# Strassen's scheme for the key and value projections of a four-layer kernel, with the query projection kept

### Which function is being tuned?

```python
def proj(x, W, bias):
    y = x @ W.T + bias
    y = y.reshape(b, s, H, dk, M)
    return jnp.transpose(y, (0, 2, 1, 3, 4))
qh = proj(q, Wq, bq)      # q = layernorm(x)
kh = proj(k, Wk, bk)      # k = v = ctx_4096
vh = proj(v, Wv, bv)
def interfere(x):
    return x + 0.1 * amp[0] * jnp.einsum('bhsdi,hij->bhsdj', x, interference)
qh, kh, vh = (interfere(qh), interfere(kh), interfere(vh))
scores = jnp.einsum('bhqdm,bhkdm->bhqkm', qh, kh) / math.sqrt(dk)
...
```

### What does the change do?

The stage of keys and values is written anew. It has eight phases of 512 tokens, four for the keys and four for the values. In a phase weight and context are cut in 2 x 2 blocks (512 outputs x 512 features, 512 features x 256 tokens), and the four blocks of the result are made from seven products of blocks in place of eight, in the form with shared sums (S1 to S4 of the weight, T1 to T4 of the context). A key product is 48 matmuls of 256 moving columns, a value product 24 of 512. Partial results stay in PSUM: ScalarE or VectorE copies a bank pair to another one, and TensorE goes on summing there. The sums of weights are made once for each weight, those of the context in each phase. The keys' results are stored through six buffers; k0 in memory is ordered [tile, j, row] in place of [tile, row, j]. Six rows of Wk and the first four context blocks are loaded in the query stage (before: four rows and four tiles).

```diff
 def project_q(nc, e):
...
-            for r in range(RAW):
-                sp.dma_start(e.raw[:, r, :], e.i["Wk0"][r * P:(r + 1) * P, :]).then_inc(e.wk_loaded[r], 16)
+            for r in range(6):
+                rows = e.raw[:, r, :] if r < 4 else e.raw_more[:, r - 4, :]
+                sp.dma_start(rows, e.i["Wk0"][r * P:(r + 1) * P, :]).then_inc(e.wk_loaded[r], 16)
...
-                    for t in range(4):
-                        sp.dma_start(e.cin[:, t], e.i["ctxT"].rearrange("(c p) t -> p c t", p=P)[:, :, t * P:(t + 1) * P]
-                                     ).then_inc(e.c_in, 16)
+                    for k, i in enumerate((0, 1, 3, 5)):
+                        part = slice(k // 2 * 2 * P, (k // 2 + 1) * 2 * P)
+                        sp.dma_start(e.first_blocks[:, k], e.i["ctxT"].rearrange("(c p) t -> p c t", p=P)[
+                            :, 4 * (k % 2):4 * (k % 2) + 4, part]).then_inc(e.block_in[i], 16)
...
 def project_kv(nc, e):
...
+    PHASES, WEIGHTS = 8, 2
+    RING, HI_RING, COLS = 10, 3, 2 * P
...
+        bank_of = {0: zb, 1: zb, 2: wb, 3: zb, 4: xb, 5: wb, 6: xb}
...
+                    for part, buf in enumerate(bufs):
+                        rows = keys[buf][:].rearrange("p b o t -> p b (o t)")
+                        for j, r in K_ROWS:
+                            if j % 2 == 1 - part:
+                                r = slice(4 * r.start, 4 * r.stop)
+                                to = e.k0[first:first + 2, j].rearrange("b r (p h x) -> (r p) b h x", p=4, h=2)[r, :, oh, :]
+                                sp.dma_start(to, rows[r]).then_inc(stored[buf], 16)
...
+            def combine(n, which):
+                o = {k: source(7 * n + k) for k in range(7)}
+                if which == "T3":
...
+                    if n == 0:
+                        for k in range(2):
+                            dve.wait_ge(e.q_out[k], e.q_total)
+                    dve.tensor_tensor(o[4][:], o[5][:], o[3][:], ALU.subtract).then_inc(combined["T3"], 1)
+                if which == "T2":
...
+                    dve.tensor_tensor(o[2][:], o[4][:], o[0][:], ALU.add).then_inc(combined["T2"], 1)
...
+            def second_weight(w, h):
...
+                dve.tensor_tensor(weight_half(to, h), weight_half(a, h), weight_half(b, h), ALU.subtract).then_inc(weight_set["S2"], 1)
...
+                if i == 0 and keyed(n):
+                    act.wait_ge(mm, product_done(7 * n, h))
+                    if n:
+                        act.wait_ge(c12, 2 * n - 1 + h)
+                    for q in qs:
+                        a = act.activation(bank_block(wb, q), bank_block(zb, q), ACT.Identity, bias=first_bias(n, q))
+                    a.then_inc(copied_a, 1)
...
+            def product(n, i, h):
+                m = 7 * n + i
+                pair = bank_of[i]
+                if h == 0:
+                    pe.wait_ge(lo_done, m + 1)
+                if n % 4 == 0:
+                    pe.wait_ge(w_lo, split_done(weight(n), i, h if keyed(n) else 1))
+                if i == 0 and n:
+                    pe.wait_ge(p5_out, 2 * n - 1 + h)
+                if i == 1:
+                    pe.wait_ge(copied_a, 2 * n + h + 1)
+                if i == 3:
+                    pe.wait_ge(c11_lo, 2 * n + h + 1)
+                if i == 4:
+                    pe.wait_ge(copied_b, 2 * n + h + 1)
+                if i == 6:
+                    pe.wait_ge(c22, 2 * n + h + 1)
+                opens = i in (0, 3)
+                if keyed(n):
+                    for q in (2 * h, 2 * h + 1):
+                        to = pair[:, h, (q % 2) * COLS:(q % 2 + 1) * COLS]
+                        for c in range(4):
+                            for x, y in ((0, 0), (0, 1), (1, 0)):
+                                a = pe.matmul(to, (whi, wlo)[x][i][:, c, q * P:(q + 1) * P],
+                                              (chi[m % HI_RING], low(m))[y][:, c, :], start=opens and q % 2 == c == x == y == 0,
+                                              stop=c == 3 and x == 1, skip_group_check=True)
+                else:
+                    for c in range(4):
+                        for y, x in ((0, 0), (0, 1), (1, 0)):
+                            a = pe.matmul(pair[:, h, :], (chi[m % HI_RING], low(m))[y][:, c, h * P:(h + 1) * P],
+                                          (whi, wlo)[x][i][:, c, :], start=opens and c == x == y == 0,
+                                          stop=c == 3 and y == 1, skip_group_check=True)
+                a.then_inc(mm, 1)
...
 def ffn0_project1(nc, e):
...
+            act.wait_ge(e.x1_out[1], 16 * (B // 2) + START)
             w.split_hi(act, 0)
             w.split_hi(act, 1)
             turned_hi(0, 0, 0)
-            act.wait_ge(e.x1_out[1], 16 * (B // 2) + START)
```

More of the change, by code:

```diff
@@ L51 @@
 START = 32
-TOP = 229248
 def done(t):
@@ L296, in project_q @@
         mm = sem("q_mm"); qhi = sem("q_qhi"); qlo = sem("q_qlo")
-        e.wk_loaded = [later(e, nc, f"wk_loaded{r}") for r in range(RAW)]
+        e.wk_loaded = [later(e, nc, f"wk_loaded{r}") for r in range(6)]
         q_out = e.q_out = [later(e, nc, f"q_q_out{s}") for s in range(2)]
@@ L565, in _, with fill_at, buffers, pieces @@
                     turn(TURN_AT[n] + 1)
+QUADS = ("C11", "C22", "C12", "C21")
 def project_kv(nc, e):
[L570 to L574, removed]
+    PHASES, WEIGHTS = 8, 2
+    RING, HI_RING, COLS = 10, 3, 2 * P
+    LO_AT, HI_AT, SRC_AT = 75904, 133248, 190592
+    SPLITS = ((0, 0), (0, 1), (1, 0), (1, 1), (2, 0), (2, 1), (3, 0), (3, 1), (4, 0), (4, 1), (5, 0), (5, 1), (6, 0), (6, 1))
+    LATER_SPLITS = ((0, 0), (0, 1), (4, 0), (4, 1), (1, 0), (1, 1), (2, 0), (2, 1), (3, 0), (3, 1), (5, 0), (5, 1), (6, 0), (6, 1))
+    RESULTS = ("X1", "X2", "A", "B", "D", "X0")
+    USES = (("C11", 0, 1.5, 3.6), ("C11", 1, 1.5, 3.6), ("C12", 1, 3.5, 8.8), ("C22", 1, 4.5, 7.4), ("C22", 0, 5.3, 7.4),
+            ("C12", 0, 6.3, 8.8), ("C21", 0, 6.5, 9.4), ("C21", 1, 6.5, 9.4))
+    VALUE_BUFFERS = {"C11": "B", "C22": "X2", "C12": "X1", "C21": "A"}
+    keyed = lambda n: n < 4
+    weight = lambda n: n // 4
+    at = lambda name, offset, shape, dt=F32: nc.alloc_sbuf_tensor_at(name, shape, dt, offset=offset)
+    FILLS = {}
+    def fill_at(tick, place, f):
+        FILLS.setdefault((tick, place), []).append(f)
+    for tick, place, r in ((0, 1, 4), (0, 1, 5), (0, 2, 6), (0, 2, 7)):
+        fill_at(tick, place, ("w", 0, r))
+    for w in (1,):
+        for tick, place, r in ((-3, 1, 4), (-2, 1, 5), (-1, 1, 6), (0, 1, 7), (1, 2, 0), (2, 1, 1), (3, 1, 2), (3, 2, 3)):
+            fill_at(28 * w - 7 + tick, place, ("w", w, r))
+    fills = [("w", 0, r) for r in range(4)]
+    for key in sorted(FILLS):
+        fills += FILLS[key]
+    FILL = {f: k for k, f in enumerate(fills)}
+    BUFFER, ready_at = {}, dict.fromkeys(RESULTS, 0)
+    for n in range(4):
+        for quad, part, first, last in USES:
+            BUFFER[n, quad, part] = min(RESULTS, key=lambda k: ready_at[k])
+            ready_at[BUFFER[n, quad, part]] = 7 * n + last
+    def buffers(n, quad):
+        return (BUFFER[n, quad, 0], BUFFER[n, quad, 1]) if keyed(n) else (VALUE_BUFFERS[quad],)
+    def pieces(n, part):
+        return (2, 3)[part] if n < 4 else 1
+    total, FREE, KEPT = dict.fromkeys(RESULTS, 0), {}, {}
+    for n in range(PHASES):
+        if n == 4:
+            KEPT.update(total)
+        for quad, part, first, last in USES:
+            if keyed(n) or part == 0:
+                FREE[n, quad, part] = total[buffers(n, quad)[part]]
+                total[buffers(n, quad)[part]] += 16 * pieces(n, part)
@@ L584, in project_kv @@
-        e.q_first, e.k_first = [q0, q1], [k0, k1]
[L585 to L603, removed]
@@ L604, in project_kv @@
-        row_in = sem("kv_row_in")
-        block = ctx.enter_context(nc.Block())
[L606 to L619, removed]
+        wsrc = [at(f"pj_wsrc{i}", LO_AT + 8192 * i, [P, 4, 512]) for i in range(7)]
@@ new lines, in project_kv @@
+        clo = [at(f"pj_clo{k}", src_at[k], [P, 4, COLS], F32R) for k in range(RING)]
+        chi = [at(f"pj_chi{k}", 55424 + 4096 * k, [P, 4, COLS], F32R) for k in range(HI_RING)]
+        a21, a22 = at("pj_a21", 22656, [P, 4, 512]), at("pj_a22", 30848, [P, 4, 512])
+        raw = at("pj_raw", 67712, [P, 2, D])
+        fold, bvf, bkf = e.fold, e.bvf, e.bkf
+        place_of = {"A": 14208, "B": 43136, "D": 51328, "X0": 39040, "X1": 6016, "X2": 10112}
+        keys = {k: at(f"pj_out_{k}", v, [P, 2, 4, P]) for k, v in place_of.items()}
@@ new lines, in project_kv @@
+        e.wo_hi = at("wo_hi", HI_AT, [P, NC, D], F32R)
+        banks = ps("pj_banks", [P, 8, 512])
+        zb, wb, xb, fb = banks[:, 0:2, :], banks[:, 2:4, :], banks[:, 4:6, :], banks[:, 6:8, :]
+        bank_of = {0: zb, 1: zb, 2: wb, 3: zb, 4: xb, 5: wb, 6: xb}
+        differences = sem("su_differences")
+        late_in = [sem(f"pj_late_in{r}") for r in range(2)]; raw_in = [sem(f"pj_raw_in{k}") for k in range(2)]
```

(307 more changed lines are left out.)

464 lines of the change are left out of this document (275 added, 189 removed).

### Where does the old version spend its time?

How to read it: one execution, slowest core, us unless ns; L and a number is a source line. 1 busy time by engine, 2 the same in 40 slices (tenths; PEclk the granted TensorE clock), 3 DMA queues, 4 the chain that set the end, 5 groups by cost and what they waited for, 6 DMA issues and landing times. The chain is left out here.

```text
span 1992.5 us, 46921 instructions
## 1 busy us (share of the span) xinstructions
PE 1912.3 (96%) x18846; PEld 1514.7 (76%) x18846; DVE 1053.3 (53%) x1813; ACT 706.5 (35%) x1145; POOL 443.8 (22%) x373
## 2 busy tenths in 40 slices
PE   8999999999998999999999899999799999999998
PEld 8988888888876777777776478888467777777787
DVE  6542322121125555555554566564678888884546
ACT  3221320111013444344344223333456676674211
POOL 0000000000002111111110333334456666651000
PEclk9999999999997999999999999999799999999999
DMA  6423544435277445445452445554754444532444
GB/s 227 147 107 127 169 148 156 148 104 198 86 278 283 165 192 220 170 193 217 166 199 76 165 169 190 189 189 162 219 168 138 145 144 147 152 112 105 144 144 141
DMA packets 171678, 328.74 MB, mean 165 GB/s; under 512 B 58320, under 2 KB 92752, under 8 KB 163344
## 3 DMA queue, kind: packets, MB, share of 16 engines
q1 hardware_dynamic: 169440, 326.05, 46.3%
q10 hardware_dynamic: 2096, 0.61, 0.1%
HBM read 200.25 MB, written 125.83 MB: 164 GB/s over the span
## 5 line engine op out<-in xcount | busy, mean ns | idle before, releaser
L1486 ACT ACTIVATE a_pt<-a_st_bank 128x1024 f32<-128x1024 f32 x128 | 131.2, 1025 | 267.3 <-PE a_st_bank L1535 267.3
L1831 POOL TENSOR_TENSOR a_sm<-a_sm,a_nmax 113x1024 f32<-113x1024 f32 x84 | 159.7, 1908 | 86.0 <-DVE a_nmax L1882 86.0
L1428 DVE TENSOR_REDUCE a_nmax<-a_s_bank 128x8 f32<-128x1024 f32 x122 | 149.2, 1223 | 12.8 <-PE a_s_bank L1523 6.3
L1398 POOL TENSOR_TENSOR wo_xin<-wo_xin,wo_gbias 128x1024 f32<-128x1024 f32 x16 | 38.1, 2382 | 362.1 <-DMA wo_xin<-in_x 362.1
L1876 DVE TENSOR_TENSOR a_sm<-a_s_bank,a_band 113x1024 f32<-113x1024 f32 x84 | 102.6, 1222 | 23.6 <-PE a_s_bank L2127 20.6
L227 PE MATMUL q_qb<-q_xt_hi,wq_hi 128*128 128x512 f32 (+1 forms) x320 | 111.6, 349 | 0.8 <-DVE wq_lo L169 0.8
L227 PE MATMUL q_qb<-q_xt_hi,wq_lo 128*128 128x512 f32 (+1 forms) x320 | 111.0, 347 | 0.0
L227 PE MATMUL q_qb<-q_xt_lo,wq_hi 128*128 128x512 f32 (+1 forms) x320 | 110.9, 347 | 0.0
L2127 PE MATMUL a_s_bank<-a_ks,a_qs 64*49 64x256 f32 x1344 | 96.2, 402 | 14.8 <-DVE a_sm L1876 8.8
L1228 PE MATMUL f_banks<-f_hi,f_xt_hi 128*128 128x512 f32 x256 | 105.7, 413 | 3.7 <-DVE f_x L1124 2.3
L1882 DVE TENSOR_REDUCE a_nmax<-a_sm 113x16 f32<-113x1024 f32 x84 | 102.5, 1220 | 2.9
(11 more groups left out here) (248 smaller groups left out, 4449.0 us busy)
## 6 DMA issues: line engine op xcount, KB each, us to landing
k<-raw SPq DMA_DIRECT2D x64, 256.0 KB, 2.5
a_qs<-q SPq DMA_DIRECT2D x16, 1024.0 KB, 5.5
a_ks<-k SPq DMA_DIRECT2D x16, 1024.0 KB, 7.4
a_vraw<-v SPq DMA_DIRECT2D x32, 304.0 KB
q_xin<-in_x SPq DMA_DIRECT2D x16, 512.0 KB, 4.5
q<-q_out_lo SPq DMA_DIRECT2D x32, 256.0 KB, 2.6
q<-q_out_hi SPq DMA_DIRECT2D x32, 256.0 KB, 2.7
kv_cin<-in_ctxT SPq DMA_DIRECT2D x16, 512.0 KB, 5.0
```

The source lines that it names most:

```text
L1398: pool.tensor_tensor(xin[:, k, :], xin[:, k, :], gbias[:], ALU.add).then_inc(based, 1)
L1428: dve.tensor_reduce(to, scores[:].rearrange("p b (h x) -> p b h x", h=4), X, ALU.max, negate=True).then_inc(maxed, 1)
L1486: act.activation(pt[:, s % 2], st_bank[:].rearrange("p b (h x) -> p (b h) x", h=4), ACT.Exp).then_inc(expd, 1)
L1831: pool.tensor_tensor(sm[live, k], sm[live, k], nmax[live, k, :].unsqueeze(2).to_broadcast([LIVE, 16, KEYS]), ALU.add).then_inc(shifted, 1)
```

### How long did it take before?

| what | value |
|---|---|
| time, median of 3 runs | 1990.04 us (1987.39 to 1990.24) |
| the profiled execution | 1994.3 us, span 1992.5 us |
| TensorE (PE) busy | 1912.3 us, 96% of the span |
| VectorE (DVE) busy | 1053.3 us, 53% |
| ScalarE (ACT) busy | 706.5 us, 35% |
| key and value stage on PE, first fold to last product | 223.2 us to 607.5 us of the span |
| granted TensorE clock, mean | 0.986 of full speed |

### What was predicted before the run?

The prediction took TensorE to bound the key and value stage: 1990 us, less 34 us of matmuls, plus 13 us of waits (8 start, 4 result buffers, 1 feed-forward), gave 1969 us, range 1954 to 1990.

### What happened to the run time?

Slower: a run takes 1.0% more time than it did.

The changed kernel takes 2009.22 us (median, 2007.18 to 2012.22), against 1989.35 us for the kernel before in the same comparison: 1.0104 times as long, with an interval of 1.0089 to 1.0120. The change costs about 20 us where 21 us of gain were forecast.

What follows compares the result with a forecast made beforehand.

Steps and rivals of the forecast that it cites:

- seven products in place of eight save 34 us of matmuls: Key and value stage: TensorE's matmuls fall from 346 us to 312 us, a gain of 34 us.
- the start would cost 8 us of TensorE's waits: Start of the key and value stage: first sums, weights and low parts crowd two products; 8 us of new TensorE waits.
- The wait for the last query stores: Start of the stage: the first context sum waits for these stores, which ScalarE already waited 6.8 us for before.
- result buffers freed late may cost 4 us: Key phases: 47.5 MB move in some 170 us, 280 GB/s; late freeing of result buffers may cost 4 us.
- stores which can't keep up: Four key phases: at 220 GB/s they take 216 us, not about 170; time about 2010 us; slower by over 0.2%: 0.09.
- the earlier wait in the feed-forward stage: Feed-forward stage, behind the key and value stage: an earlier wait there may cost 1 us.

### Why was the prediction wrong?

The main cause of the slower time is twofold, and both halves are waits that the change brings beside its arithmetic. First, in the new stage loads stand behind key stores in SyncE's queue: with the context blocks and Wv rows issued from ScalarE's queue, and nothing else changed, the stage fell from 386.7 to 368.1 us and the kernel from 1.0104 to 1.0010 times the time of before. Second, VectorE's longer program moves its loop in attention 1 to a place where each of its two jumps back waits some 6 us for code, with four packets on a code queue around each jump and none in the kernel before: 34 idle instructions that move it again took the kernel from 1.0104 to 1.0029, and 222 such instructions in the kernel before made it 1.0083 times as long. With both taken away the changed kernel took 0.9924 times the time of before.

Point by point:

- That TensorE bounds the stage and that seven products in place of eight save 34 us of matmuls: right. The new matmuls cost 0.118 us (256 columns) and 0.225 us (512), as read before; 1344 x 0.118 + 672 x 0.225 = 310 us against 346 us, 36 us less. TensorE's busy time fell by 25 us only; its mean granted clock from the first fold to the first score behind the stage was 0.96, against 1.00 before.
- That the start would cost 8 us of TensorE's waits: right in size. It waited 1.2 us for the first and 7.0 us for the third product. The wait for the last query stores, 6.8 us before, is not in it: the first context sum began at 239.5 us right behind VectorE's work ahead of it. The reason was only partly the one given, so the size is partly luck: sums of VectorE that took longer beside GpSimd's make up 6.2 us of the chain that ended the longer wait (see the last section).
- That result buffers freed late may cost 4 us: this step failed. What TensorE waited for was not a buffer but loads, and they came late because of their place in SyncE's line. SyncE issues in program order; a Wv row stood behind a wait of 9.1 us for VectorE, five key stores, a context block and ten more key stores that took 13.7 us to issue, and a context block behind 25 us of stores and loads. TensorE waited 12.3 and 4.3 us, its granted clock fell after each (to 0.50, and to a mean of 0.57 over the first 4 us), and moving the loads to another queue gave 18.6 us in the stage. The amount of traffic had been added up, but not the order in which one engine issues it.
- That stores which can't keep up are the strongest way to a slower time, at about 2010 us: the time came out there by luck, for the most part by other mechanisms. Over the four key phases the DMA moved 187 GB/s on average in 213 us; with nothing but the loads moved to the other queue it moved 207 GB/s in 193 us, 287 in a window of 40 us, and TensorE never waited in that window. A part of that rival is seen: in the burst around the late Wv row the DMA's share was 0.94, and SyncE's stores took up to 2.0 us to issue. But TensorE need not wait for that.
- That the earlier wait in the feed-forward stage costs 1 us: not seen. From the first score of attention 0 to the last projection of that stage the kernel after is 3.4 us shorter, and there the granted clock averaged 1.00 in the feed-forward stage against 0.98 before. A cost of 1 us can't be told beside that, and why the clock fell in the kernel before isn't shown.
- Two terms were missing. The sum had nothing but that 1 us for the stages behind, whose code is otherwise untouched; attention 1 lost 12.2 us all the same, 11.3 of them at VectorE's two jumps. And it had nothing for the ends of the stage: 6.4 us of waits around the change from keys to values, and 3.2 us more between the stage's last matmul and the next stage's first, where ScalarE's program puts the last row of first scores behind its last two copies of values. That one is read from the timeline alone and wasn't tried.

The jumps show in this case's runs as a matter of place: 6.30 and 5.76 us with the loop at instruction 1097, 0.41 and 0.37 us at 1131 with the idle instructions, 6.05 and 5.90 us at 1097 in the kernel before with 222 of them, and 0.41 and 0.37 us at 875 in the kernel before as it was; the smaller code queue has 41, 32, 41 and 30 packets. The Trainium skill, page "Runtime: NRT & Kernel Launch", section "Instruction fetch mechanics", states that code is fetched in blocks of 256 instructions, of which two are held, and that a taken branch to a place outside them waits for a fetch. The trace agrees in kind. The loop has 264 instructions in the built program and at 875 or at 1097 would fit two blocks by that count, so where the blocks really begin stays open.

### What carries over to other kernels?

When arithmetic is traded for more moves, add up not only the bytes of a stage but the order in which each issuing engine sends them: a load that the bounding engine needs soon must not stand behind a row of stores. When an engine's program grows, look at every loop behind it for idle time at the jumps, even in stages that were not touched; a few idle instructions are a cheap test of it. And a good count of matmuls says what a change can give, while the waits in the new stage's trace say what it gives.

### What did the hardware show unexpectedly?

VectorE was held by GpSimd in the chain at the start of the stage. The timeline of the kernel after, first VectorE, then GpSimd:

```profile
242.02 3.28 DVE L893 TENSOR_TENSOR pj_src<-kv_first_blocks,pj_src 128x1024 f32<-128x1024 f32 x1
245.22 1.21 DVE L924 TENSOR_TENSOR pj_wsrc<-pj_wsrc,pj_wsrc 128x1024 f32<-128x1024 f32 x1
...
247.73 3.33 DVE L938 TENSOR_TENSOR pj_wsrc<-pj_wsrc,pj_wsrc 128x1024 f32<-128x1024 f32 x1
...
254.62 3.26 DVE L938 TENSOR_TENSOR pj_wsrc<-pj_wsrc,pj_wsrc 128x1024 f32<-128x1024 f32 x1
```

```profile
240.81 3.41 POOL L833 TENSOR_TENSOR kv_first_blocks<-kv_first_blocks 128x1024 f32<-128x1024 f32 x1 [84.04 <-DVE pj_src L879]
246.51 3.46 POOL L843 TENSOR_TENSOR pj_wsrc<-pj_wsrc,pj_wsrc 128x1024 f32<-128x1024 f32 x1 [2.29 <-DVE pj_wsrc L924]
253.41 3.39 POOL L843 TENSOR_TENSOR pj_wsrc<-pj_wsrc,pj_wsrc 128x1024 f32<-128x1024 f32 x1 [3.43 <-DVE pj_wsrc L924]
```

A sum of 128x1024 takes VectorE 1.21 us; the three that begin during a sum on GpSimd take 3.26 to 3.33 us, and each ends about 1.1 us after GpSimd's does: 3.28 + 3.33 + 3.26 - 3 x 1.21 = 6.2 us, in the chain that ends TensorE's wait of 7.0 us at 259.2 us. The Trainium skill, page "SBUF — State Buffer", section "SBUF: two separate sides", says that an operation of VectorE with two inputs in SBUF and one of GpSimd exclude each other for a whole instruction; the rows agree. What the sums would take on VectorE alone wasn't tried.

Also unexpected: after its waits of 4.3, 7.0 and 12.3 us in the stage, TensorE's granted clock was 0.57, 0.50 and 0.50 in the next 3 to 4 us of work, so that the wait of 12.3 us cost about 14 (the 16 small fold matmuls of that weight row took 3.5 us, where the next row's took 1.95 us at the full clock; a weight has eight such rows, so 128 of these matmuls and not 64).
